# Two transformer layers with mixtures of experts: attention operands in two row halves, four PSUM banks for the maxima and two for the exponentials

### What is the reference?

```
B, S, D, H = 4, 1024, 128, 16                 # head size 8
xn = layernorm(x)
# layer 0, attention (the part that the change touches)
q = (xn @ Wq.T + bq).reshape(B, S, 16, 8) * 8 ** -0.5
k = (xn @ Wk.T + bk).reshape(B, S, 16, 8);  v = (xn @ Wv.T + bv).reshape(B, S, 16, 8)
probs = softmax(einsum('bqhd,bkhd->bhqk', q, k), axis=-1)
x = x + (einsum('bhqk,bkhd->bqhd', probs, v).reshape(B, S, D) @ Wo.T + bo) + moe0(xn)   # top 2 of 8 experts
# layer 1: layernorm, attention over the heads of one token, a second mixture of experts
x = x + attn1(layernorm(x)) + moe1(layernorm(x))
```

### What does the change do?

Each unit of 4 heads is laid out as two pairs: heads 0 and 1 in partitions 0 to 50, heads 2 and 3 in partitions 64 to 114. While the exp pass is at a head of one half, the maxima matmul beside it takes a head of the other half (`max_place`). The maxima get four PSUM banks and VectorE reads two adjacent banks (two heads) with one instruction; the exp pass has two banks in place of three. The head order of the parts in DRAM changes (weights and biases are permuted on their way in), and a unit is loaded with 14 DMAs in place of 13.

```diff
-Q_PARTS = (0, 0, 1, 0, 2, 1)
-K_PARTS = (0, 1, 0, 2, 0, 1)
+Q_PARTS = (0, 0, 0, 1, 1, 2)
+K_PARTS = (0, 1, 2, 0, 1, 0)
+RUNS = ((0, 3), (3, 2), (5, 1))
+ROWS_USED = MAX_ROW + SPLIT
+SIDES = 2
+HH = GH // SIDES
+HALF = P // SIDES
-A_BANK, A_RING = 0, 3
-S_BANK, S_RING = 3, 3
+A_BANK, A_RING, A_READ = 0, 4, 2
+S_BANK, S_RING = 4, 2
-UNIT_DMAS = 2 * len(Q_PARTS) + 1
+UNIT_DMAS = SIDES * (2 * len(RUNS) + 1)
...
+def max_place(j):
+    i = j % (GH * KH)
+    return j // (GH * KH), (i % GH + HH) % GH, i // GH
...
-        ring = sb("ring", [P, UNITS, 2, GH, S], BF16)
+        ring = sb("ring", [P, UNITS, 2, HH, S], BF16)
+        kept = sb("kept", [P, UNITS * HH * S], F32)
...
             def load_unit(b, g):
-                heads = slice(g * GH * HD, (g + 1) * GH * HD)
-                for side, parts in ((0, Q_PARTS), (1, K_PARTS)):
-                    for i, part in enumerate(parts):
-                        src = parts_dram[side, part, heads, bass.ds(b * S, S)].rearrange("(h d) t -> d h t", d=HD)
-                        sp.dma_start(ring[i * HD:(i + 1) * HD, g, side, :, :], src).then_inc(unit_loaded[g], 16)
-                sp.dma_start(ring[MAX_ROW:MAX_ROW + SPLIT, g, 0, :, :], zeros_dram).then_inc(unit_loaded[g], 16)
+                for r in range(SIDES):
+                    first = (g * SIDES + r) * HD
+                    for side in range(2):
+                        for i, n in RUNS:
+                            rows = slice(HALF * r + i * HD, HALF * r + (i + n) * HD)
+                            src = parts_dram[side, b, 0:n if side else 1, first:first + HD, :] if i == 0 or side else (
+                                parts_dram[side, b, Q_PARTS[i]:Q_PARTS[i] + 1, first:first + HD, :])
+                            if not side:
+                                src = src.to_broadcast([n, HD, HH * S])
+                            sp.dma_start(ring[rows, g, side, :, :].rearrange("p h t -> p (h t)"),
+                                         src.rearrange("s d t -> d s t")).then_inc(unit_loaded[g], 16)
+                    rows = slice(HALF * r + MAX_ROW, HALF * r + ROWS_USED)
+                    sp.dma_start(ring[rows, g, 0, :, :], zeros_dram).then_inc(unit_loaded[g], 16)
...
             def max_block(b, y, j, turn_first):
-                qt, h, kh = j // (GH * KH), j // KH % GH, j % KH
+                qt, h, kh = max_place(j)
                 before = ring_before(j, A_RING, NA)
-                if before >= 0 or not turn_first:
-                    pe.wait_ge(amax_done, (b * Z + y) * NA + before + 1)
+                if j % A_READ == 0 and (before >= 0 or not turn_first):
+                    pe.wait_ge(amax_done, (b * Z + y) * (NA // A_READ) + before // A_READ + 1)
                 q0 = half * QH + qt * P
-                pe.matmul(psum[:, A_BANK + j % A_RING, :], ring[:, g, 0, h, q0:q0 + P],
-                          ring[:, g, 1, h, kh * BANK:(kh + 1) * BANK], start=True, stop=True).then_inc(ascores, 1)
+                rows = slice(h // HH * HALF, h // HH * HALF + ROWS_USED)
+                pe.matmul(psum[:, A_BANK + j % A_RING, :], ring[rows, g, 0, h % HH, q0:q0 + P],
+                          ring[rows, g, 1, h % HH, kh * BANK:(kh + 1) * BANK], start=True, stop=True).then_inc(ascores, 1)
...
-                            pe.matmul(psum[:, S_BANK + n % S_RING, :], ring[:, g, 1, h, s * P:(s + 1) * P],
-                                      ring[:, g, 0, h, half * QH:(half + 1) * QH], start=True, stop=True).then_inc(scores, 1)
+                            rows = slice(h // HH * HALF, h // HH * HALF + ROWS_USED)
+                            pe.matmul(psum[:, S_BANK + n % S_RING, :], ring[rows, g, 1, h % HH, s * P:(s + 1) * P],
+                                      ring[rows, g, 0, h % HH, half * QH:(half + 1) * QH], start=True, stop=True).then_inc(scores, 1)
...
             def maximum(b, y, j):
-                qt, h, kh = j // (GH * KH), j // KH % GH, j % KH
-                dve.wait_ge(ascores, (b * Z + y) * NA + j + 1)
-                return dve.tensor_reduce(mpart[:, y % 2, kh, h, qt:qt + 1], psum[:, A_BANK + j % A_RING, :], AX.X, ALU.max).then_inc(amax_done, 1)
+                qt, h, kh = max_place(j)
+                dve.wait_ge(ascores, (b * Z + y) * NA + j + A_READ)
+                bank = A_BANK + j % A_RING
+                dve.tensor_reduce(mpart[:, y % 2, kh, h:h + A_READ, qt], psum[:, bank:bank + A_READ, :], AX.X, ALU.max).then_inc(amax_done, 1)
```

More of the change, by code:

```diff
@@ L49 @@
 PSLOTS = 3
-A_BANK, A_RING = 0, 3
-S_BANK, S_RING = 3, 3
+A_BANK, A_RING, A_READ = 0, 4, 2
+S_BANK, S_RING = 4, 2
 PV_BANK, AUX_BANK = 6, 7
 FIRST_STORES = 1
-UNIT_DMAS = 2 * len(Q_PARTS) + 1
+ZERO_DMAS = 3
+UNIT_DMAS = SIDES * (2 * len(RUNS) + 1)
 NM_DMAS = GH
@@ L209, in two_layers @@
         ring_f = ring[:, :, :, :, :].rearrange("p a b c d -> p (a b c d)").bitcast(F32)
[L210 to L216, removed]
+        f1_raw = kept[:, 0:NCH * P].rearrange("p (c n) -> p c n", n=P)
+        f2_raw = kept[:, NCH * P:2 * NCH * P].rearrange("p (c n) -> p c n", n=P)
+        f1T = ring_f[:, 0:NCH * P].rearrange("p (c n) -> p c n", n=P)
+        f2T = ring_f[:, NCH * P:2 * NCH * P].rearrange("p (c n) -> p c n", n=P)
+        b1_parts = kept[:, 0:E * F1 // 2].bitcast(BF16)
+        parts_dram = nc.dram_tensor("qk_parts_dram", [2, B, SPLIT, D // HH, HH * S], BF16, kind="Internal").ap()
         rows_dram = [nc.dram_tensor(f"rows_dram{b}", [ROWS, D], F32, kind="Internal").ap() for b in range(B)]
@@ L219, in two_layers @@
         b1_dram = nc.dram_tensor("b1_dram", [SPLIT, E * F1], BF16, kind="Internal").ap()
-        zeros_dram = nc.dram_tensor("zeros_dram", [SPLIT, GH, S], BF16, kind="Internal").ap()
+        zeros_dram = nc.dram_tensor("zeros_dram", [SPLIT, HH, S], BF16, kind="Internal").ap()
         x_view = hidden.rearrange("b (t p) d -> p (b t) d", p=P)
@@ L327, in _ @@
                 rows = rows_dram[b].rearrange("(p r) d -> p (r d)", p=P)
-                half = GH * S // 2
-                sp.dma_start(rows[:, 0:half], ring_f[:, 0:half]).then_inc(rows_zeroed, 16)
-                sp.dma_start(rows[:, half:], ring_f[:, 0:ROWS * D // P - half]).then_inc(rows_zeroed, 16)
+                third = HH * S // 2
+                for i in range(ZERO_DMAS):
+                    sp.dma_start(rows[:, i * third:(i + 1) * third], ring_f[:, 0:third]).then_inc(rows_zeroed, 16)
             sp.wait_ge(biases_ready, 2)
@@ L347, in store_parts @@
                     sp.wait_ge(parts_ready[side], b + 1)
-                    sp.dma_start(parts_dram[side, :, :, bass.ds(b * S, S)].rearrange("s n t -> n s t"),
+                    sp.dma_start(parts_dram[side, b].rearrange("s n (h t) -> (n h) s t", h=HH),
                                  qk_parts[:, side, :, :]).then_inc(parts_stored[side], 16)
@@ L354, in _ @@
             sp.wait_ge(scratch_stored, 32)
-            sp.wait_ge(rows_zeroed, 32 * B)
+            sp.wait_ge(rows_zeroed, 16 * ZERO_DMAS * B)
             for side in range(2):
@@ L372, in store_max @@
                     n = SPLIT * QT
-                    dst = ring[MAX_ROW:MAX_ROW + SPLIT, g, 0, h, half * QH:(half + 1) * QH]
+                    rows = slice(h // HH * HALF + MAX_ROW, h // HH * HALF + ROWS_USED)
+                    dst = ring[rows, g, 0, h % HH, half * QH:(half + 1) * QH]
                     sp.dma_start(dst.rearrange("s (q c) -> s q c", q=QT),
@@ L558, in _ @@
             negated_units(1, UNITS)
-            pool.wait_ge(rows_zeroed, 32 * B)
+            pool.wait_ge(rows_zeroed, 16 * ZERO_DMAS * B)
             pool.wait_ge(x_kept, B)
@@ L585, in _ @@
                              (b2_sb[:, :], b2), (b1_raw, f_bias.rearrange("e (c n) -> (e c) n", n=P)),
-                             (qk_bias[:, 0:1], bq.rearrange("(d o) -> d o", o=1)),
-                             (qk_bias[:, 1:2], bk.rearrange("(d o) -> d o", o=1)),
+                             *((qk_bias[h:P:HH, side:side + 1], w.rearrange("(a h d) -> a d h", h=HH, d=HD)[:, :, h:h + 1])
+                               for side, w in ((0, bq), (1, bk)) for h in range(HH)),
                              (bv_bc[:, :], bv.partition_broadcast(P)), (bo_bc[:, :], bo.partition_broadcast(P)),
@@ L598, in _ @@
                 act.wait_ge(wT_ready, i + 1)
+                if i == 0:
+                    act.activation(dst[:, 0:2, :].rearrange("p c (a d h) -> p (c a) h d", d=HD, h=HH),
+                                   psum[:, i, 0:2 * D].rearrange("p (a h d) -> p a h d", d=HD, h=HH), ACT.Copy)
+                    act.activation(dst[:, 2:4, :], psum[:, i, 2 * D:4 * D].rearrange("p (c n) -> p c n", c=2), ACT.Copy).then_inc(wT_copied, 1)
+                    continue
                 act.activation(dst.rearrange("p a b -> p (a b)"), psum[:, i, :], ACT.Copy).then_inc(wT_copied, 1)
@@ L816, in _ @@
             t.then_inc(wT_ready, 1)
-            pe.wait_ge(small_loaded, 160)
+            pe.wait_ge(small_loaded, 192)
             pe.wait_ge(wT_copied, 1)
@@ L1183, in chain @@
```

(18 more changed lines are left out.)

### What did one profiled run look like?

How to read it: one execution, slowest core, us unless ns; L and a number is a source line. 1 busy time by engine, 2 the same in 40 slices (tenths; PEclk the granted TensorE clock), 3 DMA queues, 4 the chain that set the end, 5 groups by cost and what they waited for, 6 DMA issues and landing times.

```text
span 1429.0 us, 28156 instructions
## 1 busy us (share of the span) xinstructions
PE 1273.3 (89%) x7345; PEld 608.7 (43%) x7346; DVE 923.9 (65%) x2086; ACT 833.5 (58%) x1533; POOL 355.5 (25%) x628
## 2 busy tenths in 40 slices
PE   3788999997999989999999999788989999899990
PEld 2532222232232322232222222277867767577770
DVE  5778888886888868888888884035545344353211
ACT  2413776775677766677767777634555645456440
POOL 5321010210201201210301213013260744624404
PEclk8866999999999999999999999999999999899996
DMA  9342011101101110110120012144331322312212
GB/s 300 111 125 50 8 18 25 32 9 42 34 12 20 40 42 2 39 24 2 39 41 5 13 56 86 40 115 127 102 91 35 97 63 64 94 48 66 82 46 66
DMA packets 87841, 82.63 MB, mean 58 GB/s; under 512 B 10543, under 2 KB 70247, under 8 KB 87143
## 3 DMA queue, kind: packets, MB, share of 16 engines
q1 hardware_dynamic: 77980, 63.79, 17.0%
q0 software_dynamic: 8192, 16.79, 3.9%
q10 hardware_dynamic: 1536, 0.43, 0.1%
HBM read 42.53 MB, written 35.70 MB: 55 GB/s over the span
## 4 chain that ended last, share of the span: by engine, by line
PE 66%; issue 10%; DVE 8%; ACT 6%; POOL 3%; DMA 3%; SPq 2%; DVEq 1%; ACTq 0%; POOLq 0%
PE psum L897 15%; PE psum L872 13%; PE psum L925 13%; PE psum L1074 5%; PE psum L1052 4%; DVE mpart L1360 4%; PE psum L1065 2%; PE psum L971 2%; POOL v_all L553 2%; PE psum L1107 2%; SPq L374 2%; ACT probs L666 1%; DMA ring<-nmT 1%; PE psum L907 1%; ACT oT L656 1%
## 5 line engine op out<-in xcount | busy, mean ns | idle before, releaser
L1360 DVE TENSOR_REDUCE mpart<-psum 128x1 f32<-128x512 f32 x1024 | 637.3, 684 | 93.2 <-PE psum L872 92.1
L666 ACT ACTIVATE probs<-psum 128x512 f32<-128x512 f32 x1024 | 540.7, 602 | 227.0 <-PE psum L925 226.3
L872 PE MATMUL psum<-ring 128*128 128x512 bf16 x1024 | 402.7, 394 | 16.8 <-DVE mpart L1360 15.2
L925 PE MATMUL psum<-ring 128*128 128x512 bf16 x1024 | 388.7, 385 | 22.7 <-issue 9.7
L897 PE MATMUL psum<-probs,v_cur 128*9 128x512 f32 x2048 | 267.1, 595 | 6.4 <-ACT oT L656 6.3
L925 PEld LDWEIGHTS psum<-ring 128*128 128x128 bf16 x1024 | 99.1, 98 | 271.8 <-ACT probs L666 177.7
L486 POOL TENSOR_TENSOR pool_pause<-ident 128x1 f32<-128x1 f32 x172 | 34.8, 202 | 710.5 <-DVE mx L1367 657.8
L682 ACT ACTIVATE probs<-psum 128x512 f32<-128x512 f32 x168 | 98.0, 595 | 145.8 <-PE psum L1065 88.8
L872 PEld LDWEIGHTS psum<-ring 128*128 128x128 bf16 x1024 | 100.3, 98 | 181.9 <-DVE mpart L1360 129.5
L553 POOL DMA_INDIRECT v_all<-outs_dram,row_of x128 | 126.0, 984 | 185.0 <-DMA outs_dram<-probs 140.9
L1074 PE MATMUL psum<-ring,probs 128*128 x768 | 110.6, 287 | 2.8 <-DVE probs L1527 2.8
(11 more groups left out here) (204 smaller groups left out, 1066.4 us busy)
## 6 DMA issues: line engine op xcount, KB each, us to landing
ring<-qk_parts_dram SPq DMA_DIRECT2D x192, 64.0 KB
probs<-rows_dram SPq DMA_DIRECT2D x48, 256.0 KB, 3.0
outs_dram<-probs SPq DMA_DIRECT2D x48, 256.0 KB, 2.4
qk_parts_dram<-attn SPq DMA_DIRECT2D x8, 768.0 KB, 3.5
rows_dram<-ring SPq DMA_DIRECT2D x4, 1024.0 KB, 7.6
v_cur<-v_all SPq DMA_DIRECT2D x4, 576.0 KB, 4.2
x_sb<-_attn_hidden_states_dram SPq DMA_DIRECT2D x4, 512.0 KB, 7.6
rows_dram<-ring SPq DMA_DIRECT2D x4, 512.0 KB, 7.8
```

The source lines that it names most:

```text
L666: act.activation(probs[:, step % PSLOTS, h, :], psum[:, S_BANK + n % S_RING, :], ACT.Exp).then_inc(exp_done, 1)
L872: pe.matmul(psum[:, A_BANK + j % A_RING, :], ring[:, g, 0, h, q0:q0 + P], ring[:, g, 1, h, kh * BANK:(kh + 1) * BANK], start=True, stop=Tr ...
L925: pe.matmul(psum[:, S_BANK + n % S_RING, :], ring[:, g, 1, h, s * P:(s + 1) * P], ring[:, g, 0, h, half * QH:(half + 1) * QH], start=True, ...
L1360: return dve.tensor_reduce(mpart[:, y % 2, kh, h, qt:qt + 1], psum[:, A_BANK + j % A_RING, :], AX.X, ALU.max).then_inc(amax_done, 1)
```

### How long did it take before?

| what | value |
|---|---|
| time, median of 3 runs | 1429.65 us |
| span of the profiled execution | 1429.0 us |
| TensorE matmul busy | 1273.3 us (89%) |
| VectorE busy | 923.9 us (65%) |
| ScalarE busy | 833.5 us (58%) |
| chain that ended last | TensorE 66%, issue 10%, VectorE 8%, ScalarE 6% |
| 400 to 600 us (inside layer 0's attention) | TensorE 189.25, VectorE 166.92, ScalarE 138.38 of 200 us; granted clock 0.98 |

### Did it help?

Change in run time: +2.1%.

The changed kernel takes 1459.28 us (median; 1454.05 to 1466.19), against 1430.24 us for the kernel before in the same runs: a ratio of 1.0206, 95% interval [1.0169, 1.0244]. The profiled execution has a span of 1458.7 us; its mean granted clock of TensorE is 0.916, against 0.954 before.

What follows compares the result with a forecast made beforehand. The prediction took layer 0's attention to be bound by TensorE's program order. It summed 1430 + 34 (steps with maxima) + 8 (steps without) - 8 (VectorE credits) = 1464 us, 8 times in 10 between 1443 and 1502.

Steps and rivals of the forecast that it cites:

- 34 us of longer steps with maxima: Layer 0's attention, 240 steps with maxima: each takes 2.95 us in place of 2.81, 0.14 more, +34 us.
- 8 of waits: VectorE: about 3 us credited for paired reads in the 64 first blocks, some 5 us for waits that vanish.
- Two banks for the exp pass make a chain of two waits: Layer 0's attention: last score waits for the second exp, 0.52 us later; steps 2.95 us; +8 us in 16 without maxima.
- the loads change little: Loads of the units: claimed to change little, with no term in the sum.
- A head's score and a maxima matmul in the two halves overlap: Steps with maxima: paired matmuls run side by side, taking some 0.8 us of streaming out of a step.
- Two banks read by one instruction save a fixed cost on VectorE: VectorE's paired read of maxima: saves a fixed cost per instruction, about 3 us in the 64 first blocks.
- A clock that stays at half for longer: TensorE's clock: more gaps keep it at half longer, costing amounts similar to halves not overlapping; no own chance given.
- halves that do not overlap: Steps with maxima: a maxima matmul (about 0.21 us) behind the last score, step 3.16 us, kernel about 1515; no own chance.

### Why the prediction held the time, and where its reasons did not

The main cause of the measured slowdown: with the row halves the score matmuls take 51 partitions in place of 128, and with so few TensorE's granted clock falls to half in the last 16 steps and stays there. The changed kernel took 1459.3 us; with the same matmuls over 64 partitions, 13 more that add nothing to the product, and nothing else changed, it took 1428.8 us, 0.9991 [0.9975, 1.0007] of the kernel before. (The two were measured at different times; the kernel before took 1430.2 us beside the one and 1429.7 beside the other.) The time forecast was 1464 us (1443 to 1502), and that it was nearly met was luck: 34 us of longer steps with maxima, less 8 of waits, came out as a gain of 2 where the clock held, and some 30 us of lost clock, which had no term in the sum, stood in their place.

1. *Two banks for the exp pass make a chain of two waits.* Right. The third and the fourth head's score each wait for an exponential of the same step. Without maxima a step at the full clock was forecast at 2.95 us and took 2.92 (873.29 to 876.21 in the kernel with 64 partitions). Over the last 16 steps that is 50.4 us against 44.6 before, 5.8 us more, where 8 were forecast.

2. *The same chain adds 0.14 us to each of 240 steps with maxima, 34 us.* Wrong, this is the first step that failed. The commonest step took 2.86 us and not 2.95 in the first three batches: the durations were read in the last batch, where the first score reaches the exponential after 0.49 us, while in the batches before it takes 0.42, and the second exponential adds 0.49 where 0.52 was taken. In the last batch it took 2.92. Against 2.81 before, that is 0.05 in 192 steps and 0.11 in 48, together some 15 us. And the forecast credited only 8 us to vanished waits on VectorE and cheaper reads together. With the clock undisturbed (64 partitions) the whole stretch took 742.4 us against 744.6 before, so by the difference some 17 us vanished there. About 6 of them stand at the three seams between batches, for which the prediction had put nothing ("the loads change little"): from the start of the last eight instructions with V of one batch to that of the first eight of the next it is 15.3, 15.1 and 6.9 us in the kernel before, and 12.3, 12.3 and 7.1 with 64 partitions. The new layout of the operands brings this and not the banks, for with the banks of before it is 12.1, 12.0 and 6.9; by which part of the layout was not traced. Inside the batches one place shows what vanished. Before, when VectorE does routing work inside a step, TensorE stands before a maxima matmul:

```profile
247.12 0.38 PE L925 MATMUL psum<-ring 128*128 128x512 bf16 x1
248.13 0.39 PE L872 MATMUL psum<-ring 128*128 128x512 bf16 x1 [0.63 <-DVE mpart L1360]
```

That step took 3.78 us and the next 2.81; in the changed kernel the two steps with the same work took 2.86 and 3.12. That such places make up the other 11 us is not shown.

3. *A head's score and a maxima matmul in the two halves overlap, and that takes the maxima matmul out of the step.* Right: the two start within 0.11 us of each other. With the bank split alone, in the kernel before, a step took 3.08 us and the kernel 1467.9; the split with the halves takes 2.86. The halves with the banks of before (three and three) took 1414.7 us (0.9895 [0.9863, 0.9926]) in spite of their own losses to the clock. So the halves pay in the steps with maxima, the bank split costs, and together they cancel: 1428.8 us where the clock holds.

4. *Two banks read by one instruction save a fixed cost on VectorE, 3 us over the first 64 blocks.* There is such a saving, but it was sized too high. In the first turns a block takes 0.588 us with paired reads and 0.598 with single ones, 0.6 us over 64 blocks. In all, VectorE was busy for 618.8 us with 512 reads of two banks and for 637.3 with 1024 reads of one, but the time did not follow: with single reads the changed kernel took 1462.1 us, the same within the intervals.

5. *A clock that stays at half for longer was named in one sentence, at a cost like the 50 us of halves that do not overlap, and got no term in the sum.* This is the second step that failed: it was no rival but the outcome. In the last 16 steps the clock was 0.50 from about 881 to 943 us; they took 69.1 us against 50.4 with 64 partitions, 18.7 us. At the start of the exp pass the clock rose at 144 us, with 64 partitions at about 128, and between the last two batches it was at half from about 728 to 738 us, with 64 not at all; the stretch with maxima is 7.0 us shorter with them. That these 7.0 us belong to the 51 partitions is not shown: with matmuls added in the last turns alone, and still 51 partitions, the clock rose at about 129 us too and the stretch took 742.3 us. The reason given, more gaps, is not enough either. With the bank split alone, 128 partitions and the same gaps in the last turns, the clock stayed at 1.00 and the 16 steps took 50.0 us. The smaller number of partitions alone is enough to keep the clock down once a gap has brought it down: the kernel before, with its score matmuls cut from 128 to 51 partitions and nothing else, took 1785.6 us (1722.7 in the fastest of four executions), and its clock, fallen at a seam between batches at about 356 us, stayed at half until about 688 with TensorE up to 100% busy. With 128 partitions it was back some 7 us after the same seam.

   The Trainium skill, "TensorE: Matmul & The Clock Gate", Part 1, says that the clock gate is set by how busy TensorE has been recently. The traces agree in part: matmuls added in the last turns kept the clock at full there (1433.2 us). But busy time as the profile counts it does not decide alone. In the 10 us before the clock fell TensorE was 78% busy with 51 partitions; with 64 it was 74 to 80% busy in the same turns, with the added matmuls 76 to 80%, and in neither did the clock fall. After the fall, at half clock, it was 90 to 94% busy and the clock did not rise. Here the measurement decides.

What stays open: the rest of the program behind the attention took 516.4 us in the changed kernel and 512.6 with 64 partitions, against 511.7 before; I did not trace that difference. Nor was any number of partitions between 51 and 64 tried, or the same number in another place of the array, so whether it is the count that matters or a half that is taken in full is open. So is what the 13 partitions hold: here zeros in the queries and ones in the keys, and other values were not tried.

### What carries over to other kernels?

When a matmul is cut down to the partitions that hold data, look at the granted clock of every stretch afterwards, above all where TensorE has gaps: filling up with partitions that add nothing costs no time in the matmul (a step with maxima at the full clock took 2.86 us with 51 and with 64 partitions) and gave back 30 us here. A PSUM bank taken from a ring of three puts one more hand-over of the reader into each step, which can be read from a step that has one less: add the spacing of the reader's instructions. Read such durations in the stretch to which they are to be applied, not in another copy of the loop.

### What did the runs show of the hardware that was not expected?

- The granted clock depended on the number of partitions of the matmuls, at the same columns, count and order: 1429.7 us with 128 and 1785.6 us with 51 in the kernel before, and 1459.3 us with 51 and 1428.8 with 64 in the changed kernel.
- Once fallen, the clock stayed at half through stretches with TensorE 100% busy (370 to 390 us of the kernel before with 51 partitions), and such a kernel's time varied: 1722.7 to 1816.6 us over four executions, at mean clocks of 0.769 to 0.722.
- Extra matmuls with no use made the kernel faster: 1433.2 against 1459.3 us.
- VectorE maxima over two adjacent PSUM banks (1024 elements) came every 1.177 us in the first turns, those over one bank (512 elements) every 0.598 us: reading two banks at once saved 0.02 us.
- The new layout and its loads shortened the first two seams between batches from 15.3 and 15.1 us to 12.3 and 12.3.
